# Residual rows rebuilt by VectorE at the output projection from reloaded x, instead of summed by GpSimd and stored ahead

### What does this kernel compute?

```python
xn = layernorm(x)                       # (x - mean) * rstd, no weights
out = x + attn(xn) + ffn(xn)
# attn(xn): z = layernorm(xn) * ln_w + ln_b ; q,k,v projections, rope, softmax over 1024 keys,
#           16 heads of 16;  returns xn + o @ Wo.T + bo
# ffn(xn):  8 experts, each takes its top 256 rows per batch element; gathered xn rows go through
#           silu(x Wg) * (x Wu) @ Wd, times gate, scattered with add onto the rows of out
```

### Which lines change?

POOL no longer adds and stores base rows, and no longer divides. It loads the next half of x as soon as `xn` has been computed from `xin`, and stores xn to `xn_rows`. DVE keeps `1 + rstd` (`grown`) and `-mean * rstd` (`offset`) of three batch elements, since x + (x - mean) * rstd = x * grown + offset. SP loads x itself into `base`; DVE makes `x * grown + bo` in place, multiplies the quotients quarter by quarter, and adds the projection and the offset. Some steps of DVE move to other cycles.

```diff
@@ -156,6 +157,7 @@
     mv1, mv2 = sb("mv1", [P, HT, 2]), sb("mv2", [P, HT, 2])
     ve1, ve2 = sb("ve1", [P, HT]), sb("ve2", [P, HT])
     rstd1, rstd2 = sb("rstd1", [P, HT]), sb("rstd2", [P, HT])
+    grown, offset = sb("grown", [P, KEPT, TT]), sb("offset", [P, KEPT, TT])
     xnT = sb("xnT", [P, DC, HALF])
     znT = sb("znT", [P, DC, HALF])
     zn_hi, zn_lo = sb("zn_hi", [P, DC, S], F32R), sb("zn_lo", [P, DC, S], F32R)
@@ -321,7 +323,7 @@
     LOW_CYCLE = (28, 29, 30)
     END_BANKS = {("wo", q): (q // 2, q % 2) for q in range(QUARTERS)}
     ROUTER_CYCLE = (9, 19)
-    SPLIT_CYCLE = (6, 7, 17, 18)
+    SPLIT_CYCLE = (7, 8, 17, 18)
 
     LIMIT = (SCORE_LIMIT / SCALE) ** 2
     LIMIT_BITS = int(np.float32(LIMIT).view(np.int32))
@@ -460,9 +462,8 @@
                   .then_inc(sums_in, DMA)
 
         def load_base(d):
-            hold(sp, base_out, 2 * DMA * (d + 1))
             hold(sp, y_out, 2 * DMA * d)
-            rows = out[bass.ds(d * S, S), :].rearrange("(t p) n -> p t n", p=P)
+            rows = x[bass.ds(d * S, S), :].rearrange("(t p) n -> p t n", p=P)
             sp.dma_start(base[:, :, :], rows).then_inc(base_in, DMA)
 
         def spread_rec(d, qh):
@@ -502,18 +503,17 @@
             if prev is not None:
                 load_base(prev)
             store_o(b, 0)
+            hold(sp, exp_done, b * PAIRS + GROUP_PAIRS)
+            shift_rows(b, 1, wide)
             if prev is not None:
                 load_num(prev, 1)
                 spread_rec(prev, 1)
-            hold(sp, exp_done, b * PAIRS + GROUP_PAIRS)
-            shift_rows(b, 1, wide)
             load_stack(b, 2)
             store_o(b, 1)
             store_o(b, 2)
             if nxt is not None:
                 store_parts(nxt, 0)
             else:
-                sp.wait_ge(base_out, 2 * DMA * NB)
                 sp.wait_ge(xn_out, 2 * DMA * NB)
                 sp.wait_ge(side_free, jobs.base)
                 load_weights(0)
@@ -568,7 +568,7 @@
             pool.memset(v_ones[i][:, :, :, :], 1.0).then_inc(const_set, 1)
 
         def load_x(n, th):
-            hold(pool, base_out, DMA * (2 * n + th))
+            hold(pool, xn_ready, 2 * n + th)
             pool.dma_start(xin[:, :, :], x[bass.ds(n * S + th * HALF, HALF), :]
                            .rearrange("(t p) n -> p t n", p=P)).then_inc(x_in, DMA)
 
@@ -582,20 +582,13 @@
                 pool_a.mark(pool.tensor_scalar(ve[:, :], mv[:, :, 1], LN_EPS, None, ALU.add))
                 pool_a.settle(pool, hold)
                 pool.tensor_tensor(rstd[:, :], ve[:, :], minus_half[:, :], ALU.pow).then_inc(rstd_done, 1)
-
-        def base_rows(n, th):
-
+            pool_a.end()
+
+        def store_xn(n, th):
+
+            hold(pool, xn_ready, 2 * n + th + 1)
             out_rows = xn_dram[bass.ds(n * S + th * HALF, HALF), :].rearrange("(t p) n -> p t n", p=P)
             pool.dma_start(out_rows, xn[:, :, :]).then_inc(xn_out, DMA)
-            pool_a.mark(pool.tensor_tensor(xin[:, :, :], xin[:, :, :], xn[:, :, :], ALU.add))
-            pool_a.settle(pool, hold)
-            for t in range(HT):
-                last = pool.tensor_tensor(xin[:, t, :], xin[:, t, :], bo_sb[:, :], ALU.add)
-            pool_a.mark(last)
-            pool_a.settle(pool, hold)
-            to = out[bass.ds(n * S + th * HALF, HALF), :].rearrange("(t p) n -> p t n", p=P)
-            pool.dma_start(to, xin[:, :, :]).then_inc(base_out, DMA)
-            pool_a.end()
 
         def set_v(b, hg):
 
@@ -610,11 +603,6 @@
             for i in range(4):
                 last = pool.tensor_tensor(square[i][:, :], qk[:, i, :], qk[:, i, :], ALU.mult)
             last.then_inc(sq_ready, 1)
-
-        def divide(d, qh):
-
-            hold(pool, sums_in, (2 * d + qh + 1) * 2 * DC * DMA)
-            pool.tensor_tensor(num[:, :, :], num[:, :, :], rec[:, :, :], ALU.mult).then_inc(divided, 1)
 
         def gather(unit):
 
@@ -641,55 +629,48 @@
 
         def attend(b, nxt, prev):
             if nxt is not None:
-                load_x(nxt, 0)
                 deviations(nxt, 0)
+                load_x(nxt, 1)
+                store_xn(nxt, 0)
             set_v(b, 1)
-            if prev is not None:
-                divide(prev, 0)
             if nxt is not None:
-                base_rows(nxt, 0)
-                load_x(nxt, 1)
                 deviations(nxt, 1)
-            if prev is not None:
-                divide(prev, 1)
+                store_xn(nxt, 1)
             set_v(b, 2)
             if nxt is not None:
-                base_rows(nxt, 1)
                 squares(nxt, 0)
             set_v(b, 3)
             if nxt is not None:
                 squares(nxt, 1)
+                if nxt + 1 < NB:
+                    load_x(nxt + 1, 0)
                 hold(pool, side_free, jobs_of(b).done(("v", KT // 2 - 1)))
                 set_v(nxt, 0)
 
         hold(pool, const_set, 3)
         deviations(0, 0)
-        hold(pool, const_in, CONSTS * DMA)
-        base_rows(0, 0)
         load_x(0, 1)
+        store_xn(0, 0)
         deviations(0, 1)
-        base_rows(0, 1)
+        store_xn(0, 1)
         squares(0, 0)
         squares(0, 1)
+        load_x(1, 0)
         hold(pool, side_free, first_jobs.done(("v", KT // 2 - 1)))
         set_v(0, 0)
         attend(0, 1, None)
         for b in range(1, NB - 1):
             attend(b, b + 1, b - 1)
         attend(NB - 1, None, NB - 2)
-        pool.wait_ge(base_out, 2 * DMA * NB)
         pool.wait_ge(xn_out, 2 * DMA * NB)
         pool.wait_ge(parts_ready, 2 * NB)
         pool.wait_ge(top_spread, 2)
         pool.wait_ge(side_free, last_jobs.done(("lists",)))
         gather(0)
         gather(1)
-        divide(NB - 1, 0)
         for unit in range(E * UNITS):
             if unit + 2 < E * UNITS:
                 gather(unit + 2)
-            if unit == 0:
-                divide(NB - 1, 1)
             scatter(unit)
         for bp in range(UNITS):
             pool.wait_ge(scattered[bp], ST * DMA * E)
@@ -1038,6 +1019,9 @@
         def norm2(n, th):
             u = 2 * n + th
             dve.wait_ge(rstd1_done, u + 1)
+            kept = (slice(None), n % KEPT, slice(th * HT, (th + 1) * HT))
+            dve.tensor_scalar(grown[kept], rstd1[:, :], 1.0, None, ALU.add)
+            dve.scalar_tensor_tensor(offset[kept], mv1[:, :, 0], -1.0, rstd1[:, :], ALU.mult, ALU.mult)
             need(dve, xn_out, DMA * u)
             scaled(xn, xin, mv1, rstd1, xn_ready)
             dve.wait_ge(xn_ready, u + 1)
@@ -1162,11 +1146,17 @@
                 last = dve.tensor_tensor(v_sb[:, 2 * pair + t, :], bank[:, t * D:(t + 1) * D], bv_sb[:, :], ALU.add)
             last.then_inc(side_free, 1)
 
+        def widen(d, t):
+
+            dve.scalar_tensor_tensor(base[:, t, :], base[:, t, :], grown[:, d % KEPT, t:t + 1], bo_sb[:, :],
+                                     ALU.mult, ALU.add)
+
         def add_base(bank, d, quarter):
-            if quarter == 0:
-                dve.wait_ge(base_in, (d + 1) * DMA)
-            rows = base[:, 2 * quarter:2 * quarter + 2, :]
-            dve.tensor_tensor(rows, bank.rearrange("p (t n) -> p t n", t=2), rows, ALU.add).then_inc(side_free, 1)
+            for i in range(2):
+                t = 2 * quarter + i
+                last = dve.scalar_tensor_tensor(base[:, t, :], bank[:, i * D:(i + 1) * D],
+                                                offset[:, d % KEPT, t:t + 1], base[:, t, :], ALU.add, ALU.add)
+            last.then_inc(side_free, 1)
 
         def affinities_in(bank):
             dve.tensor_copy(top_scores, bank[0:LISTS, :]).then_inc(side_free, 1)
@@ -1288,9 +1278,13 @@
             cols = slice(quarter % 2 * 2 * P, (quarter % 2 + 1) * 2 * P)
             if quarter == 0:
                 dve_d.start(d)
+                dve.wait_ge(base_in, (d + 1) * DMA)
             if quarter % 2 == 0:
-                dve.wait_ge(divided, 2 * d + quarter // 2 + 1)
-
+                dve.wait_ge(sums_in, (2 * d + quarter // 2 + 1) * 2 * DC * DMA)
+            for t in range(2 * quarter, 2 * quarter + 2):
+                widen(d, t)
+            dve_d.mark(dve.tensor_tensor(num[:, :, cols], num[:, :, cols], rec[:, :, cols], ALU.mult))
+            dve_d.settle(dve)
             dve_d.mark(dve.tensor_copy(at_hi[quarter % 2][:, :, :], num[:, :, cols]))
             dve_d.settle(dve)
             dve.tensor_tensor(at_lo[quarter % 2][:, :, :], num[:, :, cols], at_hi[quarter % 2][:, :, :],
@@ -1353,12 +1347,12 @@
                     if c == 7:
                         invert(prev, 1)
                 if nxt is not None:
-                    if c == 9:
+                    if c == 6:
                         norm1(nxt, 1)
-                    elif c == 10:
+                    elif c == 9:
                         norm2(nxt, 1)
-                    elif c in (1, 12):
-                        norm3(nxt, c // 12)
+                    elif c in (1, 10):
+                        norm3(nxt, c // 10)
```

(9 more changed lines are left out.)

### What did one profiled run look like?

One profiled execution on the slowest core, in us unless ns is written; L12 is line 12 of the kernel. 1 busy time (PEld: TensorE's weight loads), 2 busy tenths in 40 slices (PEclk: granted clock), 3 DMA queues, 4 the chain that ended last, 5 costly groups with the idle time before them and its releaser, 6 DMA issues.

```text
span 1879.2 us, 28867 instructions
## 1 busy us (share of the span) xinstructions
PE 1730.0 (92%) x11240; PEld 1008.4 (54%) x11240; DVE 1088.3 (58%) x1910; ACT 1184.7 (63%) x1390; POOL 664.6 (35%) x599
## 2 busy tenths in 40 slices
PE   2459999999999999999999999889999999999997
PEld 2323434444443343443443443325888888888886
DVE  8856556655655655755746754874555555554543
ACT  0048887888788888788889778996333333333332
POOL 3332133133212312412413311003755655656653
PEclk9769999999999999999999999999999999999999
DMA  3173366458447635646547446534534434434332
GB/s 97 67 158 66 88 159 140 97 142 156 112 112 160 135 100 150 139 104 158 127 106 167 88 101 152 124 55 144 123 63 96 85 67 97 77 72 99 57 58 33
DMA packets 115250, 203.42 MB, mean 108 GB/s; under 512 B 21008, under 2 KB 59280, under 8 KB 115088
## 3 DMA queue, kind: packets, MB, share of 16 engines
q1 hardware_dynamic: 83600, 142.48, 34.4%
q0 software_dynamic: 31488, 58.74, 15.3%
HBM read 116.22 MB, written 84.93 MB: 107 GB/s over the span
## 4 chain that ended last, share of the span: by engine, by line
PE 86%; DVE 7%; ACT 3%; DMA 1%; issue 1%; POOL 1%; SPq 0%; ACTq 0%; DVEq 0%
PE o_ps L908 25%; PE score L971 19%; PE score L894 17%; PE side L788 5%; PE score L983 5%; DVE rot L1097 3%; ACT probs L737 3%; PE o_ps L983 3%; PE side L798 2%; PE side L824 2%; PE side L983 2%; PE side L772 2%; PE score L958 1%; PE side L779 1%; DMA k_stack<-k_parts 1%
## 5 line engine op out<-in xcount | busy, mean ns | idle before, releaser
L737 ACT ACTIVATE probs<-score 128x1024 f32<-128x1024 f32 x1024 | 979.4, 1027 | 229.4 <-PE score L894 229.1
L908 PE MATMUL o_ps<-probs,v_ones 128*32 128x512 f32 x4096 | 509.9, 617 | 0.0
L894 PE MATMUL score<-q_stack,k_stack 50*128 50x512 f32 x2048 | 401.7, 461 | 49.6 <-ACT probs L737 40.0
L894 PEld LDWEIGHTS score<-q_stack,k_stack 50*128 50x128 f32 x2048 | 165.7, 188 | 367.4 <-ACT probs L737 293.4
L721 ACT ACTIVATE probs<-score 128x512 f32<-128x512 f32 x128 | 76.5, 598 | 333.5 <-PE score L971 333.5
L638 POOL DMA_INDIRECT out<-probs,rot x128 | 203.3, 1588 | 182.3 <-DVE probs L1243 152.6
L908 PEld LDWEIGHTS o_ps<-probs,v_ones 128*32 128x32 f32 x4096 | 108.3, 110 | 239.8 <-issue 163.3
L611 POOL TENSOR_TENSOR square<-qk 128x512 bf16<-128x512 f32 x64 | 88.2, 1406 | 370.0 <-DVE qk L1103 370.0
L1228 DVE TENSOR_TENSOR probs<-score,probs 128x512 f32<-128x512 f32 x128 | 88.5, 691 | 209.9 <-PE score L971 181.0
L971 PE MATMUL score<-parts,q_stack 128*128 128x512 f32 x640 | 158.6, 390 | 0.0
L627 POOL DMA_INDIRECT qk<-xn_rows,rot x128 | 134.0, 1047 | 38.3 <-issue 29.0
(11 more groups left out here) (217 smaller groups left out, 2699.0 us busy)
## 6 DMA issues: line engine op xcount, KB each, us to landing
q_parts<-parts SPq DMA_DIRECT2D x16, 1024.0 KB, 4.3
k_parts<-parts SPq DMA_DIRECT2D x16, 1024.0 KB, 6.9
q_stack<-q_parts SPq DMA_DIRECT2D x64, 256.0 KB, 7.4
k_stack<-k_parts SPq DMA_DIRECT2D x64, 256.0 KB, 9.5
xin<-in_x POOLq DMA_DIRECT2D x16, 512.0 KB, 6.4
xn_rows<-xn POOLq DMA_DIRECT2D x16, 512.0 KB, 4.3
out<-xin POOLq DMA_DIRECT2D x16, 512.0 KB, 3.8
q_stack<-q_parts SPq DMA_DIRECT2D x64, 128.0 KB, 8.1
```

Of the source, the lines that this page charges most:

```text
L737: act.activation(probs[probs_of(s)][:, 2 * i:2 * i + 2, :], score[ring_of(p)][:, :, :], ACT.Exp, scale=SCALE).then_inc(exp_done, 1)
L894: last = pe.matmul(score[ring_of(p)][:, w, :], k_stack[par][rows, i, kt * P:(kt + 1) * P], q_stack[par][rows, i, qh * HALF:(qh + 1) * HALF ...
L908: last = pe.matmul(o_ps[j * KEYS_W:(j + 1) * KEYS_W, :], v_ones[par][:, kt, j, :], probs[probs_of(s)][:, j, :], start=kt == 0, stop=kt == ...
```

### How long did it take before?

| | before |
|---|---|
| median of 3 runs, us | 1882.37 (1878.55 to 1883.5) |
| profiled execution, us | 1881.0 |
| span in its trace, us | 1879.2 |
| PE busy | 1730.0 us (92%) |
| ACT busy | 1184.7 us (63%) |
| DVE busy | 1088.3 us (58%) |
| POOL busy | 664.6 us (35%) |
| chain that ended last, by engine | PE 86%, DVE 7%, ACT 3%, DMA 1%, POOL 1% |

### Faster or slower?

Faster: a run takes 1.5% less time than it did.

| | before | after |
|---|---|---|
| median, us | 1881.78 (4 runs) | 1853.31 (1851.48 to 1854.81, 4 runs) |
| ratio | 1 | 0.985, 95% interval 0.9832 to 0.9868 |
| profiled span, us | 1879.2 | 1850.0 |
| DVE busy | 1088.3 us | 1070.6 us |
| POOL busy | 664.6 us | 518.3 us |

The kernel became 28.5 us faster, about four times what was forecast (6.9 us in the prediction's sum). DVE took over POOL's divisions and the base rows and yet is busy for less time than before.

What follows compares the result with a forecast made beforehand. It took PE to bound steady attention and DVE to be the chain in the start-up. Sum: 1882.4 - 8.4 (start-up) + 0 (attention) + 1.5 (experts) = 1875.5 us; stated 1875, range 1867 to 1883.

Steps and rivals of the forecast that it cites:

- Attention, forecast 0 us: Steady attention: PE busy 144.92 of 150 us, so work moved between POOL and DVE lies off the path; 0 us expected.
- DVE's load: DVE per batch element in attention: added widenings, multiplies and additions cost some 6 us, about as much regained from POOL's long adds.
- Start-up, forecast 8.4 us: Start-up, where DVE is the chain: passes freed from POOL's adds and a shorter wait make it 8.4 us faster.
- z: Start-up, first half's four z passes: 5.60 us beside POOL's base rows, 1.29 us with POOL idle; 4.3 us to gain.
- products: Start-up, four rotary products: 5.62 us beside POOL's second adds, 2.50 us later; 3.1 us to gain.
- sums and cast: Start-up, rotary sums and the split behind them, slowed in the same stretch: about 1 us to gain.
- DVE's wait for x: Start-up: second half of x no longer waits for the base rows' store, for which DVE idled 0.77 us.
- the four small operations: Start-up, DVE's operations for `grown` and `offset`: a cost of about 0.8 us.
- Experts, forecast 1.5 us slower: First two expert units: DVE gets about 2.6 us more per unit, part showing on PE; 1.5 us slower in all.
- The way to end slower: Attention cycles 7 to 10: bunched DVE work delays PE 2 us in seven elements; with 3 us at experts, 1891 us.

### Why was the prediction wrong?

**Attention, forecast 0 us, measured 13.5 us in elements 1 to 6.** This is the step that failed. It was argued that PE is busy 144.92 of 150 us, that DVE at 89 and POOL at 40 are therefore off the path, and that what moves between them costs and brings nothing. The main cause of the measured outcome lies in the 5 us of PE's idle time that this left unread: 2.3 us of them, in every element, were one wait of PE for DVE's copy of xnT (the transposed xn) out of the bank that PE writes next. That is 13.8 us in six elements, and it vanished (PE idle 31.5 to 17.7 us over the six). DVE was late with that copy because POOL's division, copy and base rows ran beside the four rotary products ahead of it and stretched them from about 2.5 to 8.1 us. Leaving out nothing but POOL's adds took the kernel from 1881.4 to 1856.9 us; keeping all of them but placing those of the second half after the squares gave 1865.4 us, with no change in the start-up. The other way round, additions and products of the same shapes put back on POOL in the kernel after, on data that nothing needs, took it from 1853.3 to 1865.2 us, and PE waited for DVE again, 11.8 us in the six elements. A mean of 59% busy says nothing of a 10 us stretch in which DVE is fully busy and PE's next job hangs on it. The prediction knew that adds slow DVE and used it in the start-up; for attention it set it against the added passes as an average, and did not ask at which cycle the slowed passes lie. PE's list of waits had the line.

**Why DVE is slowed.** The Trainium skill, page "SBUF — State Buffer", section "Who interferes with whom", says that a DVE instruction with two SBUF inputs contends with a GpSimd instruction that reads SBUF, that a DVE pass in a 2-port mode (one that uses the pair of SBUF ports it shares with GpSimd) contends too, and that the later one is blocked until the first is done. The trace agrees: a product issued at 612.84 us, just after POOL's division (612.64, 2.38 us, ending at 615.02), took 2.72 us and ended at 615.56, 0.54 us after the division, while the same product takes 0.68 us beside an idle POOL. By the same section a pass with at most one SBUF input outside those modes is spared; here the copies of xnT and o_ps out of PSUM took 0.68 us at 620.86 and 621.46 with POOL's adds beside them, as elsewhere. The z passes, which read one tensor from SBUF, were stretched as well (5.60 us for four beside POOL's adds, 1.29 without); no run here shows in which mode they ran.

**DVE's load, forecast 6 us more per element and as much given back.** Both sides were larger than forecast. A widening (x * grown + bo, 128x256) took 0.48 us, estimated from the z pass of that shape as 0.32; a multiply took 0.68 us (0.63); all added passes came to some 7 us per element. Against this the z passes fell from 1054 to 589 ns in the mean and the products from about 1005 to 684 ns, which gave back some 8.7 us per element. In sum DVE is busy 9 us less in the six elements.

**Start-up, forecast 8.4 us, measured 10.8 us.** The terms held: z 3.9 us (forecast 4.3), products 3.1 (3.1), sums and cast 1.35 (about 1), DVE's wait for x gone (0.77); the four small operations for `grown` and `offset` cost 0.3 us and not 0.8. DVE's last step of the start-up (the split of q and k into two parts) ended at 95.4 us before and 86.4 after, 9.0 us earlier. What was not in the sum is the first load of q_stack and k_stack, which the chain crosses: the part of it on the chain took 9.35 us and not 11.79, less 0.8 us lost on the store ahead of it. Before, the load of x for element 1 was issued at 103.7 us, 1.8 us ahead of that part; after, at 89.2 us, 8.1 us ahead of it. The other traces agree: in the three kernels made from the one before, with x issued 1.8 us ahead, the same part took 11.5 to 11.9 us, and in the kernel after with GpSimd's work put back, with x issued 8.1 us ahead, 9.8 us. No run moved this load of x alone. With only the adds left out the start-up gained 9.6 of the 10.8 us.

**Element 0, not forecast, 4.6 us.** 1.2 us is the same wait of PE; 3.4 us is clock loss (1 minus PE's granted clock, summed over the stage), 3.42 us before and 0 after. With the adds left out, with them moved later, with only the divisions on DVE, and with GpSimd's work put back, this loss was 3.4, 1.7, 3.4 and 3.4 us, so it is not put down to a part of the change. The 1.0 us in the last element goes with a clock loss of 1.7 us before and 0 after.

**Experts, forecast 1.5 us slower, measured 0.7.** DVE is busy 4.6 us more there, but in the first 89 us of this stage its waits for others fell from 42.6 to 37.8 us, so the added passes fit into time in which it had waited.

**The way to end slower** (work of DVE bunched in cycles 7 to 10, 2 us of waits of PE in each element) did not occur: after the change PE waits for DVE nowhere in elements 1 to 6, only for ACT, 17.7 us as before.

### What carries over to other kernels?

When the bounding engine is at 96% of a stage, read its few waits by name before calling the others off the path: a wait that recurs once per iteration is worth its length times the iterations, and the engine that caused it may be a third one. Compare the mean of one kind of pass with its shortest instances; where DVE passes of one shape differ by a factor of 2 to 4, look at what GpSimd did at that moment, and first try to move the GpSimd work to another place, which here brought 16 us for two lines exchanged. Moving such work onto DVE can lower DVE's busy time.

### What did the runs show of the hardware?

DVE float32 products of 128x512 from SBUF took 0.68 us alone and 2.72 us beside one GpSimd operation of 128x1024 that had just begun. GpSimd is held up as well: its copy of 128x512, issued at 614.97 us while a product ran until 615.56, took 1.07 us, and 0.61 us otherwise.

PE's idle time does not tell how much clock it loses. Before, after the wait of 2.3 us, the clock was granted at half, 1.2 of 2.4 GHz, for some 3.4 us, a loss of 1.7 us, with PE busy throughout (windows of 1 us: length, then busy time of PE, PEld, DVE, ACT and POOL, granted clock of PE, DMA share, GB/s):

```profile
621.00:622.00 1.00, 0.41 (x2) 0.37 (x3) 1.00 (x2) 0.10 (x1) 1.00 (x2) 1.00 0.00 0
622.00:623.00 1.00, 1.00 (x5) 0.81 (x4) 1.00 (x3) 0.00 (x0) 1.00 (x2) 0.69 0.00 0
623.00:624.00 1.00, 1.00 (x5) 0.35 (x5) 1.00 (x4) 0.00 (x0) 0.70 (x2) 0.50 0.17 41
624.00:625.00 1.00, 1.00 (x8) 0.35 (x11) 1.00 (x3) 0.29 (x1) 0.15 (x1) 0.50 0.45 125
625.00:626.00 1.00, 1.00 (x10) 0.28 (x12) 0.97 (x4) 1.00 (x2) 0.00 (x0) 0.60 1.03 371
```

It is tempting to count this loss to the wait. But that element loses 3.4 us of clock in all, half of it between 591 and 596 us, where PE had not idled. After the change, without the wait, the same element again loses 3.4 us, at two places (569 to 574 and 621 to 625 us) where PE had not idled. Over six elements the loss was 18.8 us before and 20.5 after; it was 11.9 us with GpSimd's work put back, where PE idled 11.9 us more than after. What decides between these was not settled.
